# Four convolution layers and attention on one core: f32 scores in four row groups, and a rewoven preparation and head

## The edit

- **Scores.** Queries and keys are kept in f32, the queries four times over in the four groups of 32 partitions, the keys packed so that four key tiles lie in the four groups. Four f32 matmuls with 32 rows each make the scores of a quad of key tiles; four bf16 matmuls with three rows each add the negated maximum, which ScalarE copies from PSUM. The step of the loop is a quad (8 to a block) instead of a pair (16). The exponential is still taken over 1024 columns at a time. VectorE copies each block's queries into a buffer.
- **Preparation.** The split into three bf16 parts and its copies by DMA go; TensorE fills banks with projected queries, keys, packed keys and packed values by weights repeated four times, and ScalarE and VectorE take them. These fills are spread over the eight tiles of image 1 and over the blocks.
- **Tiles.** In a merged block a tile's corners are weighted and summed ahead of the maxima of the same step.
- **Sums.** The last block's sums of image 0 are divided in the first block of image 1.
- **Head.** `x` is loaded in halves, GpSimd's three quad writes of either deformable stage go to VectorE and ScalarE, and positions, offsets and the first band are ordered and waited for in smaller parts.

```diff
-KEY_PAIRS = TILES // 2
+KEY_QUADS = TILES // 4
-CHUNKS = [2] * 8 + [3] * 4 + [2] * 2 + [0] * 2
+SCORED = [4, 5, 5, 5, 5, 4, 4, 0]
+MERGED_SCORED = [3, 7, 3, 7, 3, 6, 3, 0]
+LAST_SCORED = [0, 0, 6, 7, 7, 7, 5, 0]
# TensorE, one step of a block
-                    for h in range(2):
-                        pe.matmul(dst[h], ka[b][:, keys[h]], qa[b][:, here], start=True, stop=False)
-                    for h in range(2):
-                        done = pe.matmul(dst[h], kb[0:rows_b, keys[h]], qb[0:rows_b, here], start=False, stop=True)
-                    done.then_inc(scored, 1)
+                    wait(pe, probs_ready, lin(n, 2))
+                    if s == 0:
+                        pe.wait_ge(q_ready, lin((var, stp, start + NBLK * b), 1, 1))
+                    for i in range(4):
+                        mine = slice(C * i, C * i + C)
+                        pe.matmul(psum[:, SCORES + i, :], keys[b][mine, P * s:P * s + P], q_now[mine, :],
+                                  start=True, stop=False)
+                    if s == 0:
+                        pe.wait_ge(nm_rows, lin((var, stp, start + NBLK * b), 1, 1))
+                    for i in range(4):
+                        mine = slice(C * i, C * i + SPLITS)
+                        done = pe.matmul(psum[:, SCORES + i, :], ones_h[mine, :], nm_row[mine, :], start=False, stop=True)
+                        if i % 2:
+                            done.then_inc(scored, 1)
...
+                    for half in range(2):
+                        if weighing:
+                            weigh(*earlier, half)
+                        score_chunks(b_next, nxt, range(cuts[1 + half], cuts[2 + half]))
# VectorE, one step of a block
+                    if tiles and s % 2 == 0:
+                        weight_corners(1, *merged_pair(j, s // 2))
+                        sum_corners(1, *merged_pair(j, s // 2))
+                    largest(b_next, nxt, range(c, c + scored_at[s]))
+                    c += scored_at[s]
+                    if s == KEY_QUADS - 1 and more:
+                        take_queries(b_next, nxt)
                         negated(b_next, nxt)
+                    if s and not first:
+                        sum_part(*before(b, j), s - 1)
# the head: quads of either deformable stage
-            pool.wait_ge(norm_ready, NORM_0 + 1)
-            for b, q in ((0, 3), (1, 2), (1, 3)):
-                const(quad_write(pool.tensor_scalar, q, 0, b), quads_ready[b])
-                for b, q in ((0, 0), (0, 1), (1, 0)):
-                    quad_write(v.tensor_scalar, q, d, b).then_inc(quads_ready[b], 1)
+                for b, q, y0, y1 in ((0, 0, 0, H), (0, 1, 0, H), (0, 3, 0, H // 2), (1, 0, 0, H), (1, 3, 0, H)):
+                    quad_write(v.tensor_scalar, q, d, b, y0=y0, y1=y1).then_inc(quads_ready[b], 1)
-                for b, q in ((0, 2), (1, 1)):
-                    quad_write(act.activation, q, d, b, on_scalar=True).then_inc(quads_ready[b], 1)
+                for b, q, y0, y1 in ((0, 2, 0, H), (0, 3, H // 2, H), (1, 1, 0, H), (1, 2, 0, H)):
+                    quad_write(act.activation, q, d, b, on_scalar=True, y0=y0, y1=y1).then_inc(quads_ready[b], 1)
```

More of the change, by code:

```diff
@@ L343, in quad_write, with taken, fill_ahead, before @@
             return op(dst, src, scale, bias, ALU.mult, ALU.add)
+        def taken(b, fills):
+            var, stp, start = fills
+            if not isinstance(var, int):
+                return (var, stp, start - 6 * (b + 1))
+            n = start - FILLS * b
+            passed = 0 if n <= NBLK else 6
+            return (0, 0, start - passed - 6 * b)
+        def fill_ahead(b, j):
+            var, stp, start = j
+            return (var, stp, start + FIRST_FILLS + FILLS * b)
+        def before(b, j):
+            if b and isinstance(j[0], int) and j[2] == 0:
+                return 0, (0, 0, NBLK - 1)
+            return b, (j[0], j[1], j[2] - 1)
+        def scored_in(b, last, tiles):
+            if last:
+                return LAST_SCORED if b == 0 else NONE_SCORED
+            return MERGED_SCORED if tiles else SCORED
         @block.sync
         def _(sp):
-            for b in range(B):
-                sp.dma_start(x_of[b], x[b].rearrange("c h w -> c (h w)")).then_inc(x_loaded[b], 16)
+            for h in range(2):
+                for b in range(B):
+                    here = slice(N // 2 * h, N // 2 * (h + 1))
+                    sp.dma_start(x_of[b][:, here], x[b].rearrange("c h w -> c (h w)")[:, here]).then_inc(x_loaded[h], 16)
             sp.dma_start(off_b_row[:, 0, :], off_b).then_inc(bias_loaded, 16)
@@ L1200, in _ @@
                 row_distances(b)
+            for b in range(B):
                 row_weights(b)
+            copy_image()
             find_reach()
@@ L1393, in dense_and_tiles @@
                 copy_parts(DENSE - 1)
-            def do_pair(b, pair):
-                for u in range(2):
-                    tile(b, pair, u)
-            def pairs(b, beside):
-                for i in range(len(beside)):
-                    do_pair(b, pair_of(i))
-                    for work in beside[i]:
-                        work()
             def l1_tanh_and_sign(b):
@@ new lines, in attend @@
+            def attend(b, j, first=False, last=False, tiles=False, prepare=None, ahead=False):
+                var, stp, start = j
+                for s in range(KEY_QUADS):
+                    n = (var, KEY_QUADS * stp, KEY_QUADS * (start + NBLK * b) + s)
+                    wait(act, summed, lin(n, 1, -1))
+                    for h in range(2):
+                        act.wait_ge(scored, lin(n, 2, h + 1))
+                        act.activation(probs[:, s % 2, 2 * BLK * h:2 * BLK * (h + 1)],
+                                       psum[:, SCORES + 2 * h:SCORES + 2 * h + 2, :].rearrange("p a n -> p (a n)"),
+                                       ACT.Exp).then_inc(probs_ready, 1)
+                    if s == 0 and not first:
+                        copy_sums(*before(b, j))
+                    if ahead and s == (2 if b else KEY_QUADS - 1):
+                        take_fill(b, fill_ahead(b, j), (var, stp, start + 2))
+                    if s == KEY_QUADS - 1 and sum(scored_in(b, last, tiles)) > 0:
+                        maxima_row(*((1, (0, 0, 0)) if last else (b, (var, stp, start + 1))))
@@ L1516, in _ @@
             dense_and_tiles()
-            pairs(1, [[lambda: deviation(NORM_3, IMAGE[0]), l3_high], [], [], []])
+            deviation(NORM_3, IMAGE[0])
+            for t in range(2 * FIRST_MERGED):
+                tile(1, pair_of(t // 2), t % 2)
+                for n in beside_tile(t)[0]:
+                    take_fill(0, n)
+                if t == 3:
+                    l3_residual()
+            maxima_row(0, (0, 0, 0))
             attention(0)
@@ new lines, in attend @@
+                scored_at = scored_in(b, last, tiles)
+                more = sum(scored_at) > 0
+                c = 0
+                for s in range(KEY_QUADS):
+                    n = (var, KEY_QUADS * stp, KEY_QUADS * (start + NBLK * b) + s)
+                    wait(pe, probs_ready, lin(n, 2))
[5 more added lines that the diff above has]
+                                  start=True, stop=False)
@@ new lines, in attend @@
+                    m = scored_at[s]
+                    if m and c == 0:
+                        if b_next != b:
+                            pe.wait_ge(fill_read, FILLS + NBLK + 1)
+                        else:
+                            pe.wait_ge(fill_read, lin(j, 1, FILLS * b + FIRST_FILLS) if b or tiles else FILLS)
+                    earlier = (b, j, s - 1) if s else (*before(b, j), KEY_QUADS - 1)
+                    weighing = s > 0 or not first
+                    ready = min(m, 2)
@@ new lines, in attend @@
+                    half_way = ready if tiles and s % 2 == 0 else max(ready, m // 2 + ready // 2)
+                    cuts = [c, c + ready, c + half_way, c + m]
+                    score_chunks(b_next, nxt, range(cuts[0], cuts[1]))
+                    if ahead and b == 0 and s == KEY_QUADS - 1:
+                        pe.wait_ge(maxed, lin((var, stp, start + 1), MAXIMA, MAXIMA))
+                        fill(b, fill_ahead(b, j), (var, stp, start + 2))
+                    if s == 1:
+                        wait(pe, sums_copied, lin((var, stp, start + NBLK * b)))
@@ L1883, in attend @@
                         prepare(s)
-                    if s == KEY_PAIRS - 1 and more and last:
+                    if ahead and b and s == 1:
+                        fill(b, fill_ahead(b, j), (var, stp, start + 2))
+                    if s == KEY_QUADS - 1 and more:
                         turn_maxima(b_next, nxt)
-                    if tiles and s % 4 == 2:
-                        turn(1, *merged_pair(j, s // 4))
-                    if tiles and s % 4 == 3:
-                        convolve(1, *merged_pair(j, s // 4))
```

717 lines of the change are left out of this document (359 added, 358 removed).

## The computation

```python
x = x + _L0_conv_ref(_gn(x), ...)      # masked deformable 3x3, batch norm, relu
x = x + _L1_conv_ref(_gn(x), ...)      # 1x1 on sign/tanh of x and of the weights
x = x + _L2_conv_ref(_gn(x), ...)      # deformable 3x3: bilinear samples at 9 taps, then a product
x = x + _L3_conv_ref(_gn(x), ...)      # attention over the positions of each image

def _L3_conv_ref(x, w1, b1, w2, b2, w3, b3):
    f1, f2, f3 = (jnp.einsum('oc,bcn->bon', w, xf) + b[None, :, None] for ...)
    A = jax.nn.softmax(jnp.einsum('bcn,bcm->bnm', f1, f2), axis=-1)
    return (jnp.einsum('bcm,bnm->bcn', f3, A) + xf).reshape(...)
```

## Where the time went without the edit

| | |
|---|---|
| time, median of 3 runs | 1405.51 us (1403.63 to 1406.93) |
| time of the profiled execution | 1406.97 us |
| its span | 1404.8 us |
| granted TensorE clock, mean | 0.93 |
| PE / DVE / ACT / POOL busy | 88% / 73% / 46% / 39% |
| HBM read / written | 72.12 / 7.34 MB |

### Its profile

One profiled execution on the slowest core, in us unless ns is written; L12 is line 12 of the kernel. 1 busy time (PEld: TensorE's weight loads), 2 busy tenths in 40 slices (PEclk: granted clock), 3 DMA queues, 4 the chain that ended last, 5 costly groups with the idle time before them and its releaser, 6 DMA issues.

```text
span 1404.8 us, 19179 instructions
## 1 busy us (share of the span) xinstructions
PE 1233.1 (88%) x6541; PEld 516.4 (37%) x6541; DVE 1023.5 (73%) x1695; ACT 639.8 (46%) x772; POOL 541.0 (39%) x530
## 2 busy tenths in 40 slices
PE   3699994287999999965799999998988999999996
PEld 0488883043444444322233333332222222222221
DVE  5299998874866666576779888988757677777771
ACT  2567775345455545240134443444562444444443
POOL 8000000247777877776777777760000000000000
PEclk9899997598999999955699999999998999999999
DMA  1454640048333342115111111110021000000000
GB/s 42 100 127 112 127 107 1 0 143 265 126 111 114 117 151 70 49 51 131 49 53 52 50 50 51 50 43 0 1 60 31 16 0 0 0 0 0 0 0 15
DMA packets 59205, 86.62 MB, mean 62 GB/s; under 512 B 12359, under 2 KB 39495, under 8 KB 58247
## 3 DMA queue, kind: packets, MB, share of 16 engines
q1 hardware_dynamic: 44166, 55.09, 15.0%
q0 software_dynamic: 14976, 30.70, 7.2%
HBM read 72.12 MB, written 7.34 MB: 57 GB/s over the span
## 4 chain that ended last, share of the span: by engine, by line
PE 74%; DVE 16%; DMA 4%; issue 3%; ACT 2%; SPq 1%; DVEq 0%; ACTq 0%
PE psum L1700 16%; PE psum L1834 15%; PE psum L1816 8%; PE psum L1859 7%; PE psum L1863 6%; PE psum L1584 5%; DVE maxes L1088 4%; PE psum L1599 3%; PE psum L1672 3%; PE psum L1710 2%; PE psum L1532 2%; PE psum L1611 2%; DVE probs_and_weighted L831 1%; PE psum L1664 1%; DVE quads L343 1%
## 5 line engine op out<-in xcount | busy, mean ns | idle before, releaser
L501 POOL DMA_INDIRECT tile_data<-quad_table,index_u x468 | 492.4, 1052 | 161.3 <-issue 142.0
L1088 DVE TENSOR_REDUCE maxes<-psum 128x1 f32<-128x512 f32 x512 | 338.0, 683 | 126.3 <-PE psum L1816 121.2
L1458 ACT ACTIVATE probs_and_weighted<-psum 128x1024 f32<-128x1024 f32 x256 | 262.0, 1024 | 354.0 <-PE psum L1863 353.8
L1834 PE MATMUL psum<-probs_and_weighted,quads 128*64 128x512 f32 x1024 | 279.6, 625 | 0.1
L1700 PE MATMUL psum<-scratch,quad_rows_or_splits 128*128 128x512 f32 x486 | 226.9, 608 | 13.4 <-DVE scratch L917 13.4
L1863 PE MATMUL psum<-products_or_attention 67*128 (+1 forms) x512 | 155.1, 384 | 1.1 <-DVE products_or_attention L1112 1.1
L1700 PEld LDWEIGHTS psum<-scratch,quad_rows_or_splits 128*128 128x128 f32 x486 | 87.8, 192 | 126.4 <-issue 126.4
L343 POOL TENSOR_SCALAR quads<-x_state,norm 32x4096 f32<-32x4096 f32 x6 | 34.1, 5679 | 234.2 <-DVE norm L585 233.4
L928 DVE TENSOR_TENSOR probs_and_weighted<-psum,quads 128x512 f32<-128x512 f32 x81 | 55.3, 687 | 90.4 <-PE psum L1700 84.7
L1816 PE MATMUL psum<-products_or_attention 128*128 128x512 bf16 x256 | 104.1, 420 | 16.3 <-DVE maxes L1088 14.0
L1816 PE MATMUL psum<-tile_data 128*128 128x512 bf16 x256 | 93.6, 391 | 5.0 <-DMA tile_data<-quad_rows_or_splits 4.4
(11 more groups left out here) (205 smaller groups left out, 1453.5 us busy)
## 6 DMA issues: line engine op xcount, KB each, us to landing
products_or_attention<-positions SPq DMA_DIRECT2D x32, 576.0 KB, 8.2
products_or_attention<-bands SPq DMA_DIRECT2D x18, 768.0 KB, 9.6
tile_data<-quad_table,index_u POOLq DMA_INDIRECT x468, 2.5
quads<-bands SPq DMA_DIRECT2D x9, 768.0 KB, 9.3
products_or_attention<-quad_rows_or_splits SPq DMA_DIRECT2D x16, 256.0 KB, 5.4
quad_table<-quad_rows_or_splits SPq DMA_DIRECT2D x4, 768.0 KB, 9.4
tile_data<-quad_rows_or_splits SPq DMA_DIRECT2D x8, 256.0 KB, 4.9
quad_table<-quad_rows_or_splits SPq DMA_DIRECT2D x2, 640.0 KB, 9.2
```

The source lines that it names most:

```text
L501: pool.indirect_dma_start(out=out[:, k * CORNERS * C:(k + 1) * CORNERS * C], out_offset=None, in_=table, in_offset=bass.IndirectOffsetOnAx ...
L1088: v.reduce_max(maxes[:, c // NBLK, c % NBLK:c % NBLK + 1], psum[:, FREE + c % 2, :], AXIS_X)\
L1458: act.activation(probs[:, s % 2, :], psum[:, SCORES + 2 * (s % 2):SCORES + 2 * (s % 2) + 2, :] .rearrange("p a n -> p (a n)"), ACT.Exp).th ...
L1834: last = pe.matmul(psum[2 * C * h:2 * C * h + 2 * C, SUMS, :], f3[b][:, 2 * s + h, :], probs[:, s % 2, BLK * h:BLK * h + BLK], start=s == ...
```

## On the chip

Run time went down by 5.0%.

The changed kernel takes 1336.24 us (median of 4 runs, 1333.83 to 1338.35) against 1406.22 us of the kernel before: a ratio of 0.9502, 95% interval 0.9475 to 0.9529. The profiled execution has a span of 1336.5 us, 68.3 us less than before.

A forecast was written before the change was run, and what follows sets the result against it. The prediction took GpSimd's gathers to set the pace until 941 us and TensorE after them, with VectorE becoming as full. It summed 1405.5 - 14 (head) - 60 (image 1) - 24 (image 0's blocks) = 1307 us, range 1275 to 1345.

The forecast's parts named there:

- 7.5 us a block, 60 us in image 1: Image 1's eight blocks after the gathers: each falls from about 41.5 to 34 us, 60 us in all.
- the quad was put at 3.7 us against 4.82: TensorE's time per quad of four key tiles after the gather stream: about 3.7 us against 4.82 before.
- VectorE as full as TensorE in image 1: VectorE in a block: 32 maxima take 22 us, with sums, negation and query copy about 31 us.
- The row groups side by side: Scores on TensorE: four f32 matmuls about 0.86 us, the maxima's four 0.22; 1.1 us instead of about 1.7.
- The strongest way to the other side: Row-group matmuls run one after the other: 20 us more a block over 16 blocks, near 1730 us; slower had chance 0.04.
- Little from the preparation and the tile work, because the gathers set the end up to there: Beside the 468 gathers, 303.2 to 941 us: little gain expected; the stream's end moves only as far as its start.
- The order of the tile's work was called worth little: Reordered tile work beside the gather stream: little gain expected, since the change does not shorten a gather.
- 14 us from the head: Head before the first gather: quad writes off GpSimd, split load and rewoven order save 14 us (8 to 20).
- the quad writes off GpSimd: Head: with GpSimd out of the quad writes, both deformable stages' convolutions start some 5 us earlier each.
- 24 us from image 0's blocks behind the stream: About two and a half blocks of image 0 after the gathers end: 24 us saved.

## Afterwards

### Why the prediction had the direction right and the gain too large

Forecast were 1307 us (1275 to 1345) and faster; measured were 1336.24 us against 1406.22. The gain is 70 us, not 99, and much of it comes from other stages than forecast. That the time still lies in the range is luck in part: image 1 gave 45 us less than its 60, while the head and the preparation gave 21 us more than was counted for them.

Some words first. The first gather marks the end of the head. The maxima row, copied once per block of queries, marks the block. A quad is four key tiles, a chunk is one of the 32 score matmuls from which VectorE takes the next block's maxima, and a weighing is the product of probabilities and values. The merged blocks are the first six of image 0, which run beside the gathers.

- **Main cause.** Most of the gain comes from the head, the preparation and image 0's last two blocks, not from the scores. With the scores in row groups replaced by as many whole-array bf16 matmuls as the kernel before has, the changed kernel took 1363.3 us: 43 of the 70 us are there without row groups, and row groups are worth the other 27. The traces say where the 43 lie. The head brings the first gather forward by 19.9 us; the dense stage and the preparation behind it bring image 0's attention forward by 15.1 us more; and image 0's last two blocks took 96.9 us in that run against 114.4 in the kernel before. The merged blocks gave back 5.3 us of this in that run, and image 1, with the old form of scores in the new loop, 3.6. The share of the row groups lies in image 1's blocks and, with 4.2 us, in image 0's last two.

- **The step that failed: 7.5 us a block, 60 us in image 1.** The prediction took a block of image 1 from 41.5 to 34 us. The stage gained 14.9 us, and a block went from 39.0 to 37.8 us. Of the 6.3 us that this is off, 2.5 lie in the block of before: it had a boundary that no row stood behind; from 16 steps of 2.41 us it was 38.6, and measured 39.0. The other 3.8 us lie in the block after, which TensorE holds: eight quads were to take it 8 x 3.7 = 29.6 us, and 34 stood for that and for 31 us of VectorE. Three terms of it were too small.

  First, the quad was put at 3.7 us against 4.82. By the prediction's own figures the scores save 1.7 - 1.1 = 0.6 us, which gives 4.2. The 3.7 counts columns alone and is set against a measured time; it leaves 2.6 us for four chunks and two weighings, which the change leaves as they are and which took 3.1 us before and 3.2 us after.

  Second, the quad took 4.49 us and not 4.2. TensorE pays each time that it passes between row groups, column groups (two weighing matmuls side by side) and the whole array, and the scores in row groups add such passages; what part of the 0.3 us they make was not separated. The price shows in three places: a chunk alone between two weighings costs 0.32 us instead of the 0.22 us that a second chunk beside it adds. With the chunks dealt so that five quads of a block lose two passages, a block took 36.45 us and the kernel 1321.1 us. An instruction of two columns cost 0.19 us a quad where it broke the row groups and 0.03 us beside whole-array work. The Trainium skill, TensorEngine Tiling (Array Packing), section Key Properties, says that changing the tiling mode drains TensorE; these runs agree with it, and put 0.16 us on one passage out and back.

  Third, the new loop projects the queries of a later block on TensorE, 1.05 us in a block, which the prediction put at nothing. With the old form of the scores in the new loop a quad took 4.81 us, as in the old loop, and yet a block took 40.5 us, 1.5 longer than in the old loop.

- **VectorE as full as TensorE in image 1.** It was not a limit: with the maxima over half the columns a block fell only from 37.8 to 37.2 us.

- **The row groups side by side.** Right: four f32 matmuls of 32 rows and 128 columns took 0.96 us from start to start. The estimate was 0.86, but the row that it cites says 0.95 (7.6 us for 32 matmuls, so an eighth of it for four), and 7.6 us is less than a fifth, not a quarter, of the sum of its 64 records at 0.644 us. The strongest way to the other side, that they run one after the other at 20 us a block, did not happen. Its 1730 us was wrongly summed: the 20 us are measured from the forecast, so 16 blocks would have ended near 1307 + 320 = 1627 us.

- **Little from the preparation and the tile work, because the gathers set the end up to there.** Half right. The end of the stream did move by about as much as its start: 17.3 us (940.9 to 923.6) against 19.9. The six merged blocks did not get shorter (46.5 to 47.1 us each) although their scores did; the 36 gathers of a block took 46.7 us before and 48.1 us after. But the gathers are not the only limit: with seven gathers a tile instead of nine GpSimd waited 93.9 us for VectorE, and the merged blocks still took 46.5 us, which a loop between VectorE and TensorE takes as well. Dealing two chunks instead of three beside a tile, to take a wait out of that loop, did not help while nine gathers were left; TensorE then waited 10.4 us for samples instead. Two chunks and seven gathers at once were not tried. What the prediction missed is that attention need not end so long behind the stream: before, the last merged block ended 28 us behind the last gather (940.9 to 968.7), now 13.5 us behind it (923.6 to 937.1). That is how the 15.1 us ahead of attention came through. Their cause is not shown by a run of its own. The spreading of the preparation over the tiles is not it: with all sixteen pieces at once the time was the same, 1335.3 us.

- **The order of the tile's work was called worth little, and is a condition of the new loop.** With the tile's work put back behind the maxima, the kernel took 1462.9 us: TensorE waited 3.5 us for each sample, its granted clock in those blocks fell to 0.80, and a merged block took 68.3 us. The loop of before, with 16 small steps, took 46.5 us with that very order.

- **14 us from the head.** It gave 19.9 at the first gather. Of these, the quad writes off GpSimd are 5 us where 10 were estimated: with them back the gathers started 5.2 us later and the kernel took 1340.7 us. The positions loaded by halves are 5.8 us of the stream's start; without this the kernel took 1339.0 us, which is not clear of noise. The other 9 us were not tried apart.

- **24 us from image 0's blocks behind the stream.** The size was close, 21.8 us, largely by luck: two and a half blocks at 7.5 us are 19, no row gave 24, and the faster scores, which were to bring it, made only 4.2 us of it (the two blocks took 96.9 us with whole-array scores and 92.6 without). The other 17.5 us came with the rest of the change. In the kernel before, moving one memset of 3.47 us and one of 0.91 us out of the seventh block shortened it by 4.6 us and the kernel to 1401.6 us. How much of what is left is the split of queries and keys into three bf16 parts, which fell away, was not separated.

### What to carry to other kernels

Compare a measured step with a measured step, or a count of columns with a count of columns: half a microsecond a quad was forecast here that was only the difference between the two. Where matmuls of different tile shapes alternate, count the passages between shapes as well as the columns, and put matmuls of one shape together: dealing the same chunks out in pairs gained 15 us here, 12 of them in the blocks concerned, about half as much as the row groups themselves. Read a block's length from two equal events in the trace rather than from a step times its count with a margin. Before a loop is made of larger steps, look where an engine that works in order first needs another engine's result within a step: of two orders of the same work on VectorE one was 127 us slower here.

### What the runs showed of the hardware that was not expected

- In blocks of 68.3 us in which TensorE waited 3.5 us four times for a sample, its granted clock was 0.80 on average, and behind such a wait, at a granted clock of 0.50 (1.2 GHz), eight records that else took 1.14 us took 2.09.
- A memset of one partition with 4096 f32 values took VectorE 3.47 us, the one of 128 partitions with 1024 values beside it 0.91 us: the two times go nearly as the lengths of a row (4 to 1), not as the numbers of values.
- GpSimd's gathers kept much the same pace in both kernels: 0.94 us each at the median and 0.30 us to the next one that nothing else explains, but 1.37 us each on average, since some took up to 3.2 us: 640 us for all 468 in the changed kernel and 638 us in the one before.
